# Products that nobody reads, between groups of natural scores in the first attention

## The chip, the core and the metric

The kernel runs on one core of a Trainium2 chip. The metric is the device time of one execution in microseconds (us). TensorE multiplies matrices, VectorE (DVE) and ScalarE (ACT) work elementwise and empty TensorE's banks, GpSimd (POOL) does side work. TensorE's clock is granted at one of two levels, 2.4 GHz (1.00 in the profile's clock column) or 1.2 GHz (0.50).

## What is computed

A network of one decoupled cross attention (text and image tokens) and one transformer block with self-attention, cross attention and a gated feed-forward part. Only the first attention matters here. For each of 4 batch elements with 512 rows, 160 columns and 20 heads of 8:

```python
q = heads(x @ W_q); k_t = heads(text @ W_k); v_t = heads(text @ W_v)   # 73 text tokens
probs_t = softmax(q @ k_t.T * scale)
text_out = probs_t @ v_t
k_ip = heads(ip @ W_k_ip); v_ip = heads(ip @ W_v_ip)                   # 4 image tokens
qsem = l2norm(probs_t @ text); sem = qsem @ l2norm(ip).T
probs_ip = softmax(q @ k_ip.T * scale + 0.5 * sem) * spatial_mask[:, None]
x = (text_out + probs_ip @ v_ip) @ W_out + b_out + x
```

The block after it (self-attention over 512 keys, cross attention, feed-forward) takes about four fifths of the time and isn't edited.

## The kernel before, in words

Every engine runs a list written out by hand; semaphores order them. TensorE's list is `opening()`, then 4 elements (`b` from 0 to 3) of 20 slots (`u` from 0 to 19, one per head), `first_slot(b, u)`, then the block.

To keep the softmax in range, each row needs the largest score of each head. `natural_scores(c, i)` (its product is line 1607) makes the scores of 128 rows (group `i` of 4) of all 20 heads of element `c` in banks 0 to 3: 20 small products of 32 rows and 78 columns. VectorE's `take_natural` (lines 1130 and 1131) takes the maxima and copies four columns, and raises `nat0_taken`; group `i` waits for the count of group `i - 1`, since both use banks 0 to 3. After the fourth group `turn_max0` (line 1681) transposes the maxima into bank 7, ScalarE copies them, and `scores0` (lines 1554 and 1556) can make the transposed scores of which ScalarE takes exponentials.

For element 0 the four groups stand one after another in `opening()`, with `ip_values` (line 1674) after the first. For elements 1 to 3 they are made ahead, in slots 11, 14, 15 and 16 of the element before. The other products of a slot: `gram_rows` (line 1570, two records of one product, in every slot, into bank 4 or 5), `sem_squares` (line 1583), `turn_extra` (1591), `query_lanes` (1528 to 1531, through `weight_columns`), `turn_heads` (1620), `project_first` (1629 and 1630). `emptied7` stands at the head of a slot and waits for whoever reads bank 7, the bank that passes from job to job. In `first_slot`, `after` means that a next element exists (`b` below 3), `past` that one went before (`b` above 0), and `c` is `b + 1`. `w0q` holds the query weights of the first attention in three parts (high, low, tail), 128 partitions and 640 columns each, of a 32-bit type whose products run in one pass.

Of the kernel before, what the change touches and what calls it, by code (L numbers as in the profile page):

```python
# [18 lines left out]
P = 128  # L19
BANK = 512  # L20
# [22 lines left out]
NG = H // GH  # L43
# [19 lines left out]
def build(nc, t):  # L63

    ctx = ExitStack()
    with ctx:
# [6 lines left out]
        def sig(name):  # L73
            return Signal(sem(name))
# [3 lines left out]
        bank = [scores[:, i, :] for i in range(8)]  # L78
# [19 lines left out]
        with ExitStack() as early:  # L98
            w0q = tuple(early.enter_context(nc.sbuf_tensor("w0q" + part, [P, H * LANE], F32R))
                        for part in ("_hi", "_lo", "_tail"))  # L100
# [125 lines left out]
        def qrep(b, j):  # L226
            return slots[NG * (b % 2) + j]
# [47 lines left out]
        krep_ready = sig("krep_ready")  # L275
# [110 lines left out]
        def element(b):  # L386
            return 0 <= b < B
# [1132 lines left out]
        def _(pe):  # L1520
            mm = nc.tensor.matmul

            def need_at(s, n):
                pe.wait_ge(s.handle, n)
# [69 lines left out]
            def natural_scores(b, i):  # L1594
                if i:
                    need_at(nat0_taken, RT * b + i)
                elif b:
                    need_at(e0_ready, 2 * NG * b - 2)
                if i == 1 and b:
                    need_at(e0_ready, 2 * NG * b)  # L1600
                if i == 0:
                    need_at(q0_ready, NG * (b + 1))
                    need_at(krep_ready, NG)
                rows = slice(i * P, (i + 1) * P)
                for j in range(NG):
                    for r in range(GH):
                        last = mm(bank[r][:, KT * j:KT * (j + 1)], qrep(b, j)[lane[r], rows],
                                  krep[lane[r], b, KT * j:KT * (j + 1)], start=True, stop=True)
                last.then_inc(nat0_mm.up(), 1)
# [60 lines left out]
            def ip_values(b, one):  # L1670
                need_at(vip_ready, b + 1)
                for m in range(2):
                    rows = slice(0, P if m == 0 else TAIL)
                    last = mm(one[0:LANE + H * NIP, 0:C], vipT[rows, m, :], w0out[rows, m * (1 + b % 3), :],
                              start=(m == 0), stop=(m == 1))
                last.then_inc(vout_mm.up(), 1)

            def turn_max0(b, one):
                need_at(nat0_taken, RT * (b + 1))
                for i in range(RT):  # L1680
                    last = nc.tensor.transpose(one[:, i * P:(i + 1) * P], nmx[:, i, :], ident[:, :])
                last.then_inc(m0_tr.up(), 1)

            def turn_squares(b, one):
# [2 lines left out]
                    last = nc.tensor.transpose(one[:, i * P:(i + 1) * P], sums[:, i * P:(i + 1) * P], ident[:, :])  # L1687
                last.then_inc(n2_tr.up(), 1)

            def opening():  # L1690
                pe.wait_ge(pool_const, POOL_CONSTS)
                turn_x(0, 0, bank[6])
                turn_x(0, 1, bank[7])
                pe.wait_ge(ctx_in, 16)
                for b in range(B):
                    for k in range(ET):
                        at = (b % 2 * ET + k) * NT
                        last = nc.tensor.transpose(bank[4 + b // 2][:, at:at + NT], ctxin[:, b, k * P:(k + 1) * P],
                                                   ident[0:NT, 0:NT])
                last.then_inc(ctx_tr.up(), 1)  # L1700
                need_at(x_done, 2)
                pe.wait_ge(w0_split, 1)
                for j in range(NG):
                    query_lanes(0, j, bank[j if j < 4 else 6])
                pe.wait_ge(rep_ready, 1)
                need_at(ctx_ready, 1)
                pe.wait_ge(const_ready, POOL_FILLS)
                for j in range(NG):
                    if j >= 3:
                        need_at(krep_ready, j - 2)  # L1710
                    one = bank[KEY_BANKS[j]]
                    for kind, lo, hi in ((0, 0, NTX), (1, NTX, NT)):
                        for k in range(ET):
                            last = mm(one[:, 0:B * NT].rearrange("p (b n) -> p b n", b=B)[:, :, lo:hi],
                                      krep_room[:, kind, k, j * P:(j + 1) * P], ctxT[:, :, k, lo:hi],
                                      start=(k == 0), stop=(k == ET - 1))
                    last.then_inc(krep_mm.up(), 1)
                pe.wait_ge(w0_rest_in, 16 * (len(w0_loads) - 2))
                need_at(ctx_ready, 2)
                need_at(krep_ready, 3)  # L1720
                prepare(0, bank[5])
                natural_scores(0, 0)
                need_at(q0_ready, NG)
                ip_values(0, bank[6])
                for i in range(1, RT):
                    natural_scores(0, i)
                turn_max0(0, bank[7])
                pe.wait_ge(rep_ready, 2)
                scores0(0, 0)
                need_at(prep_evac, 2)  # L1730
                need_at(ip_taken, 1)
                need_at(vout_ready, 1)
# [37 lines left out]
            def first_slot(b, u):  # L1770
                after, past = element(b + 1), element(b - 1)
                c = b + 1
                if u in (4, 8):
                    scores0(b, u // 4 + 1)
                gram_rows(b, u)

                if u in ((4, 8, 12, 16) if b == B - 1 else (5, 9, 13, 17)):
                    sem_squares(b, u // 4 - 1)
                if past and u == (0 if b == B - 1 else 1):
                    sem_squares(b - 1, NG - 1)  # L1780
                if u or b:
                    emptied7(*((b, u - 1) if u else (b - 1, SLOTS - 1)))
                if past and u == 0:
                    turn_extra(b - 1, 3, bank[7])
                if after and u == 1:
                    turn_x(c, 0, bank[7])
                if past and u == 2:
                    turn_extra(b - 1, 4, bank[7])
                if past and u == 3:
                    turn_squares(b - 1, bank[7])  # L1790
                if after and u == 3:
                    turn_x(c, 1, bank[6])
                if u in (4, 8, 13):
                    turn_extra(b, (4, 8, 13).index(u), bank[7])
                if after and u in (5, 6, 7, 9, 10):
                    if u == 5:
                        need_at(x_done, 2 * c + 2)
                    query_lanes(c, (5, 6, 7, 9, 10).index(u), bank[7])
                if after and u == 11:
                    prepare(c, bank[7])  # L1800
                if past and u in (12, 16):
                    turn_heads(b - 1, (12, 16).index(u), bank[7])
                if after and u == 14:
                    ip_values(c, bank[7])
                if after and u in (11, 14, 15, 16):
                    natural_scores(c, (11, 14, 15, 16).index(u))
                if after and u == 17:
                    turn_max0(c, bank[7])
                if past and u in (18, 19):
                    project_first(b - 1, u - 18, bank[7])  # L1810
                if u == 0:
                    scores0(b, 1)
                if u == 12:
                    scores0(b, NG - 1)
                if u == 18:
                    scores0(c, 0)

                if b == B - 1:
                    if u in (1, 5, 6, 7):
                        turn_rows(0, (1, 5, 6, 7).index(u), bank[7])  # L1820
                    if u == 9:
                        pe.wait_ge(weight_split, len(split_jobs))
                        queries(0)
                    if u in (10, 11):
                        value_part(0, 0, u - 10, bank[7])
                    if u == 14:
                        queries(1)
                    if u == 15:
                        keys(0)
                    if u == 17:  # L1830
                        keys(1)
                    if u == 18:
                        value_part(0, 0, 2, bank[2])
                        value_part(0, 0, 3, bank[3])
                    if u == 16:
                        need_at(e0_ready, 2 * NG * B)
                    if u >= 16:
                        leading_scores(0, u - 16)
# [445 lines left out]
```

## Time and profile before

| | us |
|---|---|
| median of 3 runs | 1220.57 |
| lowest, highest | 1219.15, 1221.03 |
| the profiled execution's own time | 1220.49 |
| its span, first to last instruction | 1218.8 |
| TensorE busy in it | 1121.5 (92%) |
| VectorE busy | 806.9 (66%) |
| ScalarE busy, GpSimd busy | 496.5 (41%), 496.4 (41%) |

The chain of waits followed back from the end lies on TensorE for 77% of the span and on VectorE for 13%. In the timelines below a row is: start, duration, engine, line, operation, what is written and read, shape and count, and in brackets the idle time of the engine before it with what ended it. Time counts from the first instruction. A matmul's record goes on after the next one has started, so the pace is read from the starts.

### The profile page before, as it was taken

The numbers are of one execution on the slowest core, as the hardware profiler recorded it, in microseconds if no ns is written. First come the engines' busy times: TensorE is split into PE (matmuls) and PEld (weight loads), VectorE is DVE, ScalarE is ACT, GpSimd is POOL, SyncE is SP. The second block draws the span as 40 slices with busy tenths as digits, with TensorE's granted clock in tenths as the row PEclk, the third lists the DMA queues.
The fourth block names the chain that finished last, engine by engine and source line by source line (L and its number), as shares of the span: only waits on it lengthen the run. The fifth ranks groups of instructions, "written<-read, shape, count | busy, mean of one in ns | idle before, by whom it ended". The sixth has DMA issues, their size and how long they took to land.

```text
span 1218.8 us, 18355 instructions
## 1 busy us (share of the span) xinstructions
PE 1121.5 (92%) x7156; PEld 695.1 (57%) x7156; DVE 806.9 (66%) x1561; ACT 496.5 (41%) x724; POOL 496.4 (41%) x288
## 2 busy tenths in 40 slices
PE   7689798898999999999999999998988999998898
PEld 5344444345555655556555565554555677776777
DVE  5464657676776676666776667665338787878583
ACT  2446364444445333443334433444234444344211
POOL 5424463407745444444544656445303423122000
PEclk9699898899999999999999999998998999999999
DMA  6010102000000000000000000001000000000001
GB/s 140 1 44 1 44 1 55 1 1 1 1 1 1 1 1 1 1 23 1 1 1 1 22 1 1 1 20 68 25 1 12 23 1 1 1 1 2 1 12 33
DMA packets 17716, 16.63 MB, mean 14 GB/s; under 512 B 4428, under 2 KB 15072, under 8 KB 17632
## 3 DMA queue, kind: packets, MB, share of 16 engines
q1 hardware_dynamic: 15200, 13.84, 4.3%
q10 hardware_dynamic: 2431, 1.63, 0.5%
q8 instruction: 58, 0.95, 0.3%
q14 instruction: 27, 0.21, 0.1%
HBM read 14.15 MB, written 1.31 MB: 13 GB/s over the span
## 4 chain that ended last, share of the span: by engine, by line
PE 77%; DVE 13%; issue 5%; ACT 3%; DMA 0%; POOL 0%; SPq 0%; POOLq 0%; DVEq 0%; ACTq 0%
PE scores L1935 10%; PE scores L1894 9%; PE scores L1528 5%; PE scores L1570 4%; PE scores L1876 4%; PE scores L2108 4%; PE scores L1898 3%; PE scores L1969 3%; PE scores L1530 3%; PE scores L1529 3%; PE scores L1531 3%; PE scores L2186 3%; PE scores L2174 3%; PE scores L2195 2%; PE scores L1948 2%
## 5 line engine op out<-in xcount | busy, mean ns | idle before, releaser
L1284 DVE TENSOR_REDUCE nmax<-scores 128x2 fp32r<-128x1024 f32 x160 | 195.5, 1222 | 63.8 <-PE scores L1876 63.6
L848 ACT ACTIVATE prob<-scores 128x1024 f32<-128x1024 f32 x108 | 105.5, 1025 | 157.3 <-PE scores L1898 157.3
L635 POOL TENSOR_TENSOR ksum<-prob 128x1024 f32<-128x1024 f32 x27 | 64.8, 2401 | 220.7 <-PE scores L1948 179.5
L687 ACT ACTIVATE attnT<-scores 13x512 f32<-13x512 f32 (+2 forms) x142 | 83.7, 589 | 174.2 <-PE scores L1935 79.6
L659 POOL TENSOR_TENSOR prob<-prob,inv 128x616 f32<-128x616 f32 x40 | 50.7, 1269 | 191.6 <-DVE inv L1445 191.6
L1935 PE MATMUL scores<-prob,vals 128*64 128x512 f32 x432 | 104.6, 605 | 0.0
L848 ACT ACTIVATE probT<-scores 128x1024 f32<-128x1024 f32 x52 | 50.9, 1025 | 79.1 <-PE scores L1898 79.1
L1894 PE MATMUL scores<-q_hi,k_hi 64*128 64x512 f32 x320 | 65.6, 403 | 10.7 <-issue 8.4
L1876 PE MATMUL scores<-k_hi,q_hi 64*128 64x512 f32 x320 | 72.2, 445 | 2.4 <-DVE nmax L1284 1.4
L1898 PE MATMUL scores<-mrow,ones_r 64*128 64x512 f32 x320 | 66.6, 408 | 7.8 <-DVE mrow L1290 7.7
L639 POOL TENSOR_TENSOR ksum<-ksum,prob 128x1024 f32<-128x1024 f32 x27 | 64.3, 2383 | 5.0 <-ACT prob L848 3.0
L687 ACT ACTIVATE heads_room<-scores 128x512 f32<-128x512 f32 x60 | 35.9, 598 | 74.8 <-PE scores L2186 48.7
L642 POOL TENSOR_TENSOR ksum<-ksum,prob 128x1024 f32<-128x1024 f32 x27 | 65.0, 2409 | 2.1
L635 POOL TENSOR_TENSOR ksum<-probT 128x1024 f32<-128x1024 f32 x13 | 31.3, 2404 | 84.3 <-PE scores L1948 84.3
L1894 PE MATMUL scores<-q_lo,k_hi 64*128 64x512 f32 x320 | 64.5, 395 | 0.0
L1894 PE MATMUL scores<-q_hi,k_lo 64*128 64x512 f32 x320 | 64.5, 395 | 0.0
L1043 DVE TENSOR_TENSOR probT<-scores,prob 73x512 f32<-73x512 f32 x60 | 40.9, 681 | 35.0 <-PE scores L1570 26.4
L602 POOL TENSOR_TENSOR q_rn<-n2g,minus_half 128x20 f32<-128x20 f32 (+1 forms) x7 | 53.6, 7659 | 9.2 <-DVE n2g L1073 9.2
L687 ACT ACTIVATE vals<-scores 128x512 f32<-128x512 f32 (+5 forms) x72 | 36.7, 511 | 39.0 <-PE scores L1850 14.3
L1935 PE MATMUL scores<-probT,vals 128*64 128x512 f32 x208 | 51.5, 617 | 0.0
L2174 PE MATMUL scores<-vals,heads_room 64*128 64x77 f32 x640 | 45.1, 280 | 5.5 <-DVE prob L1433 3.0
L1935 PEld LDWEIGHTS scores<-prob,vals 128*64 128x64 f32 x432 | 26.3, 136 | 41.4 <-issue 36.7
(331 smaller groups left out, 2620.5 us busy)
## 6 DMA issues: line engine op xcount, KB each, us to landing
resid<-x ACTq DMA_DIRECT2D x4, 320.0 KB, 5.8
w2v<-L_xattn_a_wv SPq DMA_DIRECT2D x1, 1280.0 KB, 7.2
w2k<-L_xattn_a_wk SPq DMA_DIRECT2D x1, 1280.0 KB, 5.7
out<-attnT SPq DMA_DIRECT2D x4, 320.0 KB, 2.5
wo<-L_xattn_a_wo SPq DMA_DIRECT2D x1, 800.0 KB, 5.1
w2o<-L_xattn_a_wo SPq DMA_DIRECT2D x1, 800.0 KB, 7.2
w_room<-L_xattn_a_wq SPq DMA_DIRECT2D x2, 320.0 KB, 3.2
w_room<-L_xattn_a_wq SPq DMA_DIRECT2D x8, 80.0 KB, 3.0
```

What stands on the lines that cost most here:

```text
L635: nc.gpsimd.tensor_tensor(total, a[:, 0:2 * BANK], a[:, 2 * BANK:4 * BANK], ALU.add)\
L639: nc.gpsimd.tensor_tensor(total, total, c[:, 0:2 * BANK], ALU.add).then_inc(ksum_step.up(), 1)
L642: nc.gpsimd.tensor_tensor(total, total, c[:, 2 * BANK:4 * BANK], ALU.add)\
L687: nc.scalar.activation(out, in_, ACT.Copy, scale=scale).then_inc(done.up(), 1)
L848: nc.scalar.activation(ring[(2 * g + c // 2) % 3][:, half:half + 2 * BANK], two, ACT.Exp)\
L1284: nc.vector.tensor_reduce(nmax[:, g % 2, i, 0:D1 + 1:D1], scores[:, 0:2, :], X, ALU.max, negate=True)\
L1528: mm(out, w[0][:, c], n_hi[:, n, :], start=True, stop=False)
L1876: last = mm(bank[h], q_hi[half, g % QK, i * P:(i + 1) * P], k_hi[half, g % QK, :], start=True, stop=True)
L1894: mm(out[h], k[half, g % QK, keys_c], q[half, g % QK, :], start=(n == 0), stop=False)
L1898: last = mm(out[h], ones_r[half, :], mrow[half, :], start=False, stop=True)
L1935: last = mm(bank[6][half, :], vals[:, c, (2 * p + h) * D1:(2 * p + h + 1) * D1], ring[(2 * g + c // 2) % 3][:, at:at + BANK], start=(c == ...
L2174: last = mm(bank[h][:, i * NT:(i + 1) * NT], qcol2[half, g % 2, i * P:(i + 1) * P], kT2[half, p, b * NT:(b + 1) * NT], start=True, stop=True)
```

## The change

A new helper `unread(one, n)` makes `n` products of 128 by 128 with 512 columns of the query weights (high part against low part) into a bank whose content nobody reads. Each starts and stops its own sum; none waits or raises a semaphore, and no other engine learns of them.

- In the opening, three of them into bank 4 after each of the four groups of natural scores; ahead of the first three stands a wait for `krep_ready`, which `natural_scores(0, 0)` has already waited for.
- In the slots, four of them into bank 7 behind the natural scores in slot 15 of elements 0, 1 and 2, and in slot 16 of element 0 alone.

```diff
+            def unread(one, n):
+                for _ in range(n):
+                    mm(one, w0q[0][:, 0:P], w0q[1][:, 0:BANK], start=True, stop=True)
+
             def opening():
...
                 natural_scores(0, 0)
                 need_at(q0_ready, NG)
                 ip_values(0, bank[6])
+                need_at(krep_ready, NG)
+                unread(bank[4], 3)
                 for i in range(1, RT):
                     natural_scores(0, i)
+                    unread(bank[4], 3)
                 turn_max0(0, bank[7])
...
                 if after and u in (11, 14, 15, 16):
                     natural_scores(c, (11, 14, 15, 16).index(u))
+                if after and (u == 15 or u == 16 and not past):
+                    unread(bank[7], 4)
                 if after and u == 17:
                     turn_max0(c, bank[7])
```

## Rows read from the trace of the kernel before

**Rows 1.** The page: TensorE's granted clock in 40 slices, in tenths.
```profile
PEclk9699898899999999999999999998998999999999
```

**Rows 2.** Busy time by stretch: stretch, length, five engines' busy time, clock, DMA share, GB/s.
```profile
29.36:49.84 20.48, 12.58 (x89) 7.01 (x89) 7.58 (x9) 4.73 (x7) 7.83 (x6) 0.50 0.00 1
...
87.39:94.21 6.82, 6.31 (x35) 3.07 (x36) 3.56 (x6) 0.98 (x3) 0.00 (x0) 0.50 0.01 3
...
131.76:138.59 6.83, 6.23 (x23) 2.44 (x24) 2.17 (x6) 2.63 (x3) 4.37 (x4) 0.50 0.18 45
...
189.79:193.20 3.41, 3.41 (x14) 1.14 (x18) 0.99 (x3) 1.23 (x2) 3.33 (x3) 0.50 0.00 0
...
203.44:206.85 3.41, 3.41 (x14) 0.70 (x10) 3.04 (x7) 0.59 (x1) 0.00 (x0) 0.50 0.00 0
...
230.75:237.57 6.82, 6.45 (x24) 2.31 (x25) 3.26 (x10) 1.61 (x2) 4.53 (x1) 0.50 0.00 0
...
647.17:650.59 3.42, 3.35 (x16) 2.79 (x18) 2.33 (x4) 1.02 (x1) 0.00 (x0) 0.50 0.00 0
...
1145.52:1148.93 3.41, 3.41 (x15) 3.41 (x15) 0.00 (x0) 0.00 (x0) 0.00 (x0) 0.50 0.02 5
```

**Rows 3.** The same view, from the end of the sixth fall on.
```profile
237.57:1218.80 981.23, 927.72 (x5928) 596.02 (x5926) 667.65 (x1264) 385.81 (x553) 388.35 (x205) 0.99 0.03 8
```

**Rows 4.** TensorE's timeline, the opening's natural scores and the first slots.
```profile
29.18 1.48 PE L1674 MATMUL scores<-w0out,vipT 128*112 128x160 f32 x4 [0.82 <-DVE vipT L1150]
30.83 0.86 PE L1607 MATMUL scores<-krep,q_hi 32*128 32x78 f32 x12 [0.16 <-DVE ksum L1131]
...
34.06 0.87 PE L1607 MATMUL scores<-krep,q_hi 32*128 32x78 f32 x12 [1.94 <-DVE ksum L1131]
34.72 0.63 PE L1607 MATMUL scores<-krep,q_lo 32*128 32x78 f32 x8
...
40.51 1.11 PE L1681 MATMUL scores<-ident,attnT 128*128 128x128 f32 x4 [1.94 <-DVE ksum L1131]
...
44.78 2.04 PE L1570 MATMUL scores<-prob,vals 128*128 128x512 f32 x2 [1.20 <-ACT prob L699]
...
50.25 1.02 PE L1570 MATMUL scores<-prob,vals 128*128 128x512 f32 x2
```

**Rows 5.** The same timeline: 512-column products of the query weights at the lower clock.
```profile
12.66 0.63 PE L1529 MATMUL scores<-n_hi,w0q_lo 128*128 128x512 f32 x1
13.09 0.63 PE L1530 MATMUL scores<-n_lo,w0q_hi 128*128 128x512 f32 x1
```

**Rows 6.** The same products at the higher clock.
```profile
58.43 0.40 PE L1529 MATMUL scores<-n_hi,w0q_lo 128*128 128x512 f32 x1
58.66 0.40 PE L1530 MATMUL scores<-n_lo,w0q_hi 128*128 128x512 f32 x1
```

**Rows 7.** TensorE's timeline, element 0: natural scores of slots 15 and 16, next element's scores.
```profile
85.21 0.31 PE L1607 MATMUL scores<-krep,q_lo 32*128 32x78 f32 x4 [0.98 <-DVE ksum L1131]
...
87.90 0.44 PE L1607 MATMUL scores<-krep,q_lo 32*128 32x78 f32 x4 [0.87 <-DVE ksum L1131]
...
95.01 0.51 PE L1554 MATMUL scores<-q_lo,krep 32*128 32x512 f32 x4
```

**Rows 8.** The same in element 1: natural scores of slot 16, and behind slot 18's product.
```profile
146.64 0.53 PE L1607 MATMUL scores<-krep,q_hi 32*128 32x78 f32 x12 [1.09 <-DVE ksum L1131]
...
150.75 0.53 PE L1629 MATMUL scores<-w0out,vals 128*128 128x160 f32 x2
```

**Rows 9.** The same in element 2, from slot 16's transposes on.
```profile
201.03 0.65 PE L1620 MATMUL scores<-ident,a0n_odd 128*112 128x128 f32 x4 [0.39 <-DVE a0n_odd L1115]
202.77 0.31 PE L1607 MATMUL scores<-krep,q_lo 32*128 32x78 f32 x4 [1.08 <-DVE w_room L1131]
...
208.47 0.53 PE L1629 MATMUL scores<-w0out,vals 128*128 128x160 f32 x2
```

**Rows 10.** TensorE's timeline, element 1, slot 12: the hole ahead of the second fall.
```profile
132.36 0.80 PE L1554 MATMUL scores<-k_lo,krep 32*128 32x512 f32 x4 [2.69 <-DVE ksum L1131]
```

## The prediction

> **What bounds the kernel now.** I read the clock line of the page first [rows 1]: TensorE is granted its full 2.4 GHz nearly everywhere, with weaker slices, most of them in the first fifth. Next the busy times by stretch, cut where the clock changes [rows 2]. There are six stretches at 1.2 GHz (0.50) in the first attention, 29.36 to 49.84 the longest, and five in the rest of the kernel, of which the first and the last stand there. In all of them but the first TensorE works almost without a pause (6.31 of 6.82 us, 3.41 of 3.41), so there the lower clock is paid in full. From 237.57 on TensorE is busy 927.72 of 981.23 us [rows 3]: it sets the pace, and what is gained or lost earlier is carried to the end. Then TensorE's timeline around the natural scores, to see what stands ahead of a fall: holes in which it waits for VectorE's maxima (1.94 us in each round of the opening [rows 4], 0.98 and 0.87 us ahead of slots 15 and 16 of element 0 [rows 7], 0.39 and 1.08 us in element 2 [rows 9], 2.69 us in slot 12 of element 1 [rows 10]). A hole does not always bring a fall: element 1 has holes of the same kind (1.09 us [rows 8]) and keeps its clock from 138.59 to 189.79.
>
> **The price of one product.** The nearest rows are products of the same weights with the same shape: they start 0.43 us apart at 1.2 GHz (12.66, 13.09 [rows 5]) and 0.23 us apart at 2.4 GHz (58.43, 58.66 [rows 6]). So three cost 1.29 or 0.69 us, four cost 1.72 or 0.92 us, and the wait ahead of the first three is already met. Only TensorE does anything, so no other queue is passed; behind the products in TensorE's queue stand the next natural scores or the next `gram_rows`, and behind those wait VectorE and ScalarE.
>
> **The opening.** The clock falls at 29.36 [rows 2], and the first three products come behind `ip_values`, whose record ends at 30.66 [rows 4]: too late to prevent the fall. The second group started at 30.83 with a hole of 0.16 us only. Three products at 0.43 us from about 30.5 end at 31.8, so this group is some 1.0 us late. The next three sets go into the holes of 1.94 us, 1.29 us each, and delay nothing; but every round keeps a hole of about 0.65 us. Does the clock come back? Every rise that I see stands behind work without a pause: at 49.84 behind the run that begins at 44.78 [rows 4], at 193.20 and 206.85 behind stretches busy 3.41 of 3.41 us [rows 2]. Rounds that still have a hole and are half small products of 78 columns are nearer to the stretch after 131.76, which worked 6.23 of 6.83 us and stayed low the longer time. So I take it that the opening stays at 1.2 GHz up to 49.84. The run that began at 44.78 then begins at 45.8 and has 4.0 us before 49.84, more than the unbroken work ahead of the other two rises, so I leave the rise where it is. Of 1.0 us of work at 1.2 GHz that then falls behind the rise half is paid back: the opening costs 0.5 us. Its bounds: 1.0 us if the rise comes late too, and a gain if the clock returns early (first rival).
>
> **Element 0, slots 15 and 16.** Four products in slot 15 take 0.92 us at 2.4 GHz and stand where a hole of 0.87 us was ahead of slot 16's group [rows 7]; what they delay, one `gram_rows`, had that hole ahead of it. Cost about 0.1 us. With the hole closed and four more products behind the next group, TensorE has work without a pause where the clock fell at 87.39, and I take the fall as gone. Before, the way from slot 16's natural scores to the point behind slot 18's `gram_rows` took 95.01 - 87.90 = 7.11 us [rows 7]. The same instructions in element 1, at 2.4 GHz, took 150.75 - 146.64 = 4.11 us [rows 8]. That is 3.0 us won, less 0.92 us for slot 16's products, which have no hole to hide in: -3.0 + 0.1 + 0.92 = -2.0 us. Bounds: 0.1 + 1.72 = +1.8 us if the fall stays, -3.0 us if VectorE's maxima were late anyway and hid the second set.
>
> **Elements 1 and 2, slot 15.** The 0.92 us lie ahead of holes of 0.39 and 1.08 us [rows 9] and 1.09 us [rows 8] whose ends VectorE sets: cost nothing, and 0.92 us each if those holes were closed by something else. In element 2 the clock fell at 203.44. The way from slot 16's group to behind slot 18's product took 208.47 - 202.77 = 5.70 us [rows 9] against 4.11 us in element 1 [rows 8]: -1.6 us if the fall goes, 0 if it stays. I take that it goes, as TensorE then works through most of the time from 198.8 to 201. Element 1 had no fall there and wins nothing.
>
> **The falls that are not touched.** 131.76, 189.79, 230.75 and the five later ones stand behind holes in which nothing is put. But from slot 16 of element 0 on everything comes earlier, and the rows show that the same kind of place may fall for 6.83 us (131.76) or for 3.41 us (189.79) or not at all. Work at 1.2 GHz costs half its busy time: between the two lengths lie (6.23 - 3.41) / 2 = 1.4 us [rows 2]. For 131.76, the first to be moved, I take the middle of 0 and -1.4, -0.7 us; for the seven others 0, with 1.7 us up or down for a step (half of 3.41), and say two to three such steps, 4 us, as the bound of what they do together.
>
> The sum against the profiled execution's own time, 1220.49 us (span 1218.8, median of the three runs 1220.57, 0.08 us from it): 1220.49 + 0.5 - 2.0 - 1.6 - 0.7 = 1216.7 us.
>
> **Rivals.** First, the opening wakes up. What speaks for it: the holes shrink from 1.94 to 0.65 us and the products are large. Against: the hole that remains, and 131.76. If the clock is at 2.4 GHz from about 33 us on, two rounds shrink from 3.23 us (30.83 to 34.06 [rows 4]) to 2.69 us (85.21 to 87.90 [rows 7]), -1.1 us; the way from the transposes at 40.51 to the first `gram_rows` at 44.78 [rows 4] is partly ScalarE's, about -1; the unbroken run from 44.78 to 50.25 halves, 5.47 / 2 = -2.7 us. With 1.0 us for the late second group that is -3.8 instead of +0.5: 1212.4 us. The page "TensorE: Matmul & The Clock Gate" of the Trainium skill, Part 1, says that the low clock is the default state and that activity releases it; by this rule the added activity alone would bring that result. The rows agree as far as each rise follows work, but 131.76 worked and had to go on at the low clock.
>
> Second, on the other side: the products do not hold the clock in the slots. The mechanism is one: a fall is decided before the four products of slot 15 are through, since the hole of 0.98 us ahead of slot 15's group stays as it was [rows 7], and the products of slot 16 then run at 1.2 GHz. Then the opening costs 1.0, slot 15 0.1, slot 16 four times 0.43, 1.72 us, and nothing comes back: 1220.49 + 2.8 = 1223.3 us. It decides as soon as the clock still falls near 87.4. For it: the hole of 0.98 us, a smaller product density around it. Against: slots 15 and 16 of element 1 had the same holes and no fall.
>
> Third, the slots go as forecast but the untouched falls take back one or two steps of 1.7 us, as any of them may become longer or a new one may come: about 1218.7 us, no difference that can be measured. Fourth, they take four such steps, 1216.7 + 6.8 = 1223.5 us: slower.
>
> **How the numbers follow.** Forecast (1214 to 1218) 0.51; the opening wakes (1210 to 1214) 0.17; the steps taken back (1218 to 1222) 0.20; the products do not hold the clock (1223.3) 0.08; four steps (1223.5) 0.04. A measurement of this kernel can tell about 0.2% from no change, 2.4 us: faster is below 1218.1, slower above 1222.9. So faster 0.51 + 0.17 = 0.68, same 0.20, slower 0.12. The range leaves out the two slow cases, 0.12, and the lowest part of the first rival, some 0.06: 1210.5 to 1222.0 us.
>
> **What would show it.** In the profile after: stretches by clock with the first fall still from 29.4 to about 49.8 us, the second group of the opening about 1 us later and the later rounds still 3.2 us apart; no 0.50 from slot 15 of element 0 to slot 12 of element 1; the way from slot 16's natural scores to the next element's first scores near 5.0 us (4.11 + 0.92) instead of 7.11; no fall in slots 16 and 17 of element 2. A rise before 40 us shows the first rival, a fall near 87 the second. The prediction is wrong above all if the rise in the opening moves, or if the later falls change by more than three steps.

## The result, and the profile after

| | before | after |
|---|---|---|
| median of 20 runs each, us | 1220.38 | 1216.83 |
| lowest, highest | 1216.06, 1221.95 | 1211.89, 1221.34 |
| the profiled execution's own time | 1220.49 | 1212.62 |
| its span | 1218.8 | 1210.9 |

The ratio is 0.9962, 95% interval 0.9952 to 0.9973: faster by 0.38%. The medians lie 3.6 us apart; predicted were 1216.7 us, 3.7 us less than before. The executions after spread over 9.5 us, those before over 5.9 us, and the profiled one is among the faster: its 7.9 us are not the gain of the median. The two must be kept apart below. Of six more executions of this kernel (`both_again` below) one was in a slow state, at 2114.59 us, and is left out there.

The page of the kernel after, TensorE's granted clock in 40 slices (before: [rows 1]):

```profile
PEclk9699999999999999999999999999998999998899
```

Its busy times by stretch, cut where the clock changes, with the columns of [rows 2]:

```profile
28.31:48.79 20.48, 17.21 (x98) 9.91 (x98) 8.03 (x10) 3.71 (x6) 8.28 (x6) 0.50 0.00 1
48.79:130.71 81.92, 70.70 (x468) 34.36 (x464) 47.79 (x87) 46.81 (x71) 39.32 (x25) 1.00 0.08 25
130.71:134.12 3.41, 3.41 (x18) 0.70 (x10) 1.14 (x3) 1.83 (x3) 3.33 (x3) 0.50 0.00 0
134.12:226.28 92.16, 78.45 (x537) 39.17 (x529) 65.39 (x152) 47.87 (x73) 39.45 (x17) 1.00 0.09 26
226.28:229.70 3.42, 3.42 (x10) 0.58 (x10) 1.14 (x5) 1.61 (x2) 3.04 (x1) 0.50 0.00 0
...
833.86:837.27 3.41, 2.84 (x14) 2.24 (x16) 1.65 (x2) 1.32 (x2) 0.00 (x0) 0.50 0.00 0
919.19:926.02 6.83, 6.51 (x28) 4.33 (x29) 6.28 (x17) 2.37 (x5) 1.46 (x2) 0.50 0.08 18
1110.34:1120.58 10.24, 8.44 (x27) 5.90 (x28) 6.26 (x18) 4.53 (x7) 3.56 (x4) 0.50 0.00 1
1134.23:1141.06 6.83, 5.70 (x22) 5.35 (x23) 1.60 (x7) 0.00 (x0) 0.00 (x0) 0.50 0.00 0
```

A fall is a stretch at 1.2 GHz, and its end is called a rise. The fall of the opening is still there, as long as before (20.48 us), only with TensorE busier in it (17.21 against 12.58 us). From 48.79 to 130.71 nothing falls: the 6.82 us of slot 16 in element 0 are gone. So are the falls at 189.79 and 203.44 of before; those at 131.76 and 230.75 are half as long. In the block behind, one fall of before (647.17) has no counterpart, one is shorter (3.41 us at 833), others are longer (10.24 and 6.83 us at 1110 and 1134).

TensorE's timeline after in the opening (before: [rows 4]); line 1693 is the new product:

```profile
28.58 1.65 PE L1674 MATMUL scores<-w0out,vipT 128*112 128x160 f32 x4 [0.82 <-DVE vipT L1150]
30.16 1.65 PE L1693 MATMUL scores<-w0q_lo,w0q_hi 128*128 128x512 f32 x3
31.74 0.86 PE L1607 MATMUL scores<-krep,q_hi 32*128 32x78 f32 x12
...
34.97 0.87 PE L1607 MATMUL scores<-krep,q_hi 32*128 32x78 f32 x12 [0.36 <-DVE ksum L1131]
...
41.42 1.11 PE L1681 MATMUL scores<-ident,attnT 128*128 128x128 f32 x4 [0.36 <-DVE ksum L1131]
...
45.69 2.04 PE L1570 MATMUL scores<-prob,vals 128*128 128x512 f32 x2 [1.19 <-ACT prob L699]
...
50.22 1.02 PE L1570 MATMUL scores<-prob,vals 128*128 128x512 f32 x2
```

From `ip_values` to the second group it now takes 31.74 - 28.58 = 3.16 us, before 30.83 - 29.18 = 1.65: 1.51 us late. The rounds are as far apart as before (34.97 - 31.74 = 3.23 us), with the hole down from 1.94 to 0.36 us. From `ip_values` to the last row it takes 21.64 us, before 50.25 - 29.18 = 21.07: 0.57 us of the delay are left.

The same view, slots 15 to 18 of element 0 (before: [rows 7]), slot 12 of element 1 [rows 10], slots 16 to 18 of element 1 [rows 8] and of element 2 [rows 9]:

```profile
85.17 0.31 PE L1607 MATMUL scores<-krep,q_lo 32*128 32x78 f32 x4 [0.98 <-DVE ksum L1131]
...
85.85 1.20 PE L1693 MATMUL scores<-w0q_lo,w0q_hi 128*128 128x512 f32 x4
86.89 1.02 PE L1570 MATMUL scores<-prob,vals 128*128 128x512 f32 x2
87.85 0.31 PE L1607 MATMUL scores<-krep,q_lo 32*128 32x78 f32 x4
...
88.53 1.21 PE L1693 MATMUL scores<-w0q_lo,w0q_hi 128*128 128x512 f32 x4
...
92.97 0.51 PE L1554 MATMUL scores<-q_lo,krep 32*128 32x512 f32 x4
...
130.32 0.50 PE L1554 MATMUL scores<-k_lo,krep 32*128 32x512 f32 x4 [2.67 <-DVE ksum L1131]
...
143.38 0.53 PE L1607 MATMUL scores<-krep,q_hi 32*128 32x78 f32 x12 [0.76 <-DVE ksum L1131]
...
147.49 0.53 PE L1629 MATMUL scores<-w0out,vals 128*128 128x160 f32 x2
...
196.60 0.60 PE L1620 MATMUL scores<-ident,a0n_odd 128*112 128x128 f32 x4
...
197.96 0.31 PE L1607 MATMUL scores<-krep,q_lo 32*128 32x78 f32 x4 [0.76 <-DVE w_room L1131]
...
202.06 0.53 PE L1629 MATMUL scores<-w0out,vals 128*128 128x160 f32 x2
```

In element 0 the four products fill the hole of 0.87 us exactly: slot 16's group starts 2.68 us behind slot 15's, before 2.69. The way from there to the next scores takes 92.97 - 87.85 = 5.12 us, before 7.11. In element 2 it takes 202.06 - 197.96 = 4.10 us, before 5.70; the hole of 0.39 us is gone and that of 1.08 is down to 0.76, so the products there cost nothing. In element 1 the way took 4.11 us before and after. (In the slots, "the way" is the one of the prediction, from slot 16's natural scores to the point behind slot 18's `gram_rows`.)

### The profile page after: what moved, and what is told of

It is laid out like the page before. It is cut to its first block, busy times and chain, and to the rows that moved or that the text cites. A ratio compares the mean times of both kernels' runs of the same rounds, so it can differ in the third digit from the quotient of the medians.

```text
span 1210.9 us, 18411 instructions
## 1 busy us (share of the span) xinstructions
PE 1121.6 (93%) x7184; PEld 697.1 (58%) x7184; DVE 806.8 (67%) x1561; ACT 496.5 (41%) x724; POOL 496.9 (41%) x288
## 4 chain that ended last, share of the span: by engine, by line
PE 76%; DVE 14%; issue 5%; ACT 3%; DMA 0%; POOL 0%; SPq 0%; POOLq 0%; DVEq 0%; ACTq 0%
PE scores L1945 10%; PE scores L1904 9%; PE scores L1528 5%; PE scores L1570 4%; PE scores L2118 4%; PE scores L1886 4%; PE scores L1908 3%; PE scores L1979 3%; PE scores L1529 3%; PE scores L2196 3%; PE scores L1530 3%; PE scores L1531 3%; PE scores L2184 3%; PE scores L2205 2%; PE scores L1958 2%
```

## Experiments

The ratios below are to the kernel before on the same chip, with their 95% intervals.

**The two places alone.** `opening_only` leaves out the slots' products, `slots_only` those of the opening.

```diff
 opening_only
-                if after and (u == 15 or u == 16 and not past):
-                    unread(bank[7], 4)
 slots_only
-                need_at(krep_ready, NG)
-                unread(bank[4], 3)
                 for i in range(1, RT):
                     natural_scores(0, i)
-                    unread(bank[4], 3)
```

> The twelve products of the opening alone, none in the slots. My theory (the opening stays at 1.2 GHz, its products only delay): the first stretch at 1.2 GHz as long as before, about 20 us; the second group of natural scores 1.5 us later against ip_values than before (measured in the changed kernel), about 0.6 us of that left once the clock is up; the fall in slot 16 of element 0 is back. 1221.0 us against 1220.4 before. Rival (the opening's products carry the gain): 1217 us. Rival (the opening wakes in some executions): a stretch that ends near 40 us, and a time 4 us lower.

> The slots' products alone (slot 15 of elements 0 to 2 and slot 16 of element 0), none in the opening. My theory: the whole gain is theirs, and without the 0.6 us of the opening 1216.2 us; the way from slot 16's natural scores of element 0 to the next element's first scores 5.1 us at the full clock. Rival (the opening's products carry part of it): 1219 us or more.

Measured: `opening_only` 1218.94 us, ratio 0.9991 (0.9978 to 1.0004); `slots_only` 1214.33 us, ratio 0.9945 (0.9928 to 0.9962). The gain is the slots', and 1214.33 lies 1.9 us below the 1216.2 expected for them. The opening alone moves nothing that can be told from no change, so neither my 1221.0 nor the rival's 1217 is borne out. Its stretch at the lower clock stayed, though TensorE worked without a pause from 30 to 33:

```profile
30.00:50.50 20.50, 17.50 (x99) 9.99 (x99) 7.28 (x9) 4.69 (x7) 7.56 (x5) 0.50 0.00 1
30.00:33.00 3.00, 3.00 (x20) 1.90 (x21) 1.11 (x2) 0.59 (x2) 2.92 (x2) 0.50 0.01 3
```

One thing in its timeline I had not expected. The hole ahead of slot 16 in element 0 is as before, and yet no fall came there in this execution:

```profile
88.94 0.31 PE L1607 MATMUL scores<-krep,q_lo 32*128 32x78 f32 x4 [0.88 <-DVE ksum L1131]
...
93.13 0.53 PE L1554 MATMUL scores<-q_lo,krep 32*128 32x512 f32 x4
```

The way takes 4.19 us, at 2.4 GHz throughout. Another fall came in its place, at 142.6, behind slot 16 of element 1. Whether the delay from the opening did this is not shown: it is one execution, and a fall need not come in every execution of one kernel. Of the five traces without slot 15's products in element 0, the three whose opening is as before fell at this place (`before`, `slot15_el1`, `slot15_el2`), the two with another opening did not (this one and `opening_held`).

**Slot 16's products.** `slot15_only` is `slots_only` without them.

```diff
-                if after and (u == 15 or u == 16 and not past):
+                if after and u == 15:
```

> Slot 15's products alone: nothing in the opening, nothing in slot 16 of element 0. Theory A (slot 15's products, which close the hole ahead of slot 16's group, are enough): no fall behind slot 16, the same way takes 4.2 instead of 5.1 us, 1215.3 us, 0.9 below the kernel with both. Theory B (slot 16's products are needed too): the fall comes one group later, in slots 16 to 18 of element 0, the way takes about 6 us or more, 1218 us.

Measured 1214.56 us, ratio 0.9943 (0.993 to 0.9957). Theory A on the trace: no fall there, and the way is 93.42 - 89.23 = 4.19 us, against 93.82 - 88.69 = 5.13 us in `slots_only`. Slot 16's products are 0.94 us on TensorE's path for nothing in these two executions; in the median the difference is lost in the scatter. TensorE's timeline of `slot15_only`, then of `slots_only`:

```profile
89.23 0.31 PE L1607 MATMUL scores<-krep,q_lo 32*128 32x78 f32 x4
...
93.42 0.53 PE L1554 MATMUL scores<-q_lo,krep 32*128 32x512 f32 x4
```

```profile
88.69 0.31 PE L1607 MATMUL scores<-krep,q_lo 32*128 32x78 f32 x4
...
93.82 0.51 PE L1554 MATMUL scores<-q_lo,krep 32*128 32x512 f32 x4
```

**Slot 15, one element at a time.** The condition is `b == 0`, 1 or 2 with `u == 15`. Element 1 is the control: holes of the same kind, no fall there in the trace of before.

```diff
-                if after and u == 15:
+                if b == 0 and u == 15:
```

> Slot 15's four products in element 0 alone. Theory (the gain is that of the falls removed, place by place): the fall behind slot 16 of element 0 goes, 3.0 - 0.1 = 2.9 us, ratio 0.9976; the fall in slot 12 of element 1 may shorten by up to 1.4 us, ratio down to 0.9965. Rival (products anywhere do the same): equal to the other two.

> The same in element 1 alone, where the trace of before has holes of the same kind but no fall. Theory: no gain and no cost, the holes of 0.39 and 1.09 us hide them; ratio 1.000 within 0.0015. Rival (any products in these holes gain, or any added work moves the later falls to better places): 0.9975.

> The same in element 2 alone. Theory: the fall behind slot 16 of element 2 goes, 1.6 us, ratio 0.9987; all three elements together measured 0.9943, 7.0 us, of which this leaves 2.4 us to falls that only move. Rival: no gain alone, 1.000, since the fall moves into element 3.

| products in | median, us | ratio | interval |
|---|---|---|---|
| element 0 | 1218.12 | 0.9977 | 0.9968 to 0.9985 |
| element 1 | 1220.60 | 0.9994 | 0.9981 to 1.0007 |
| element 2 | 1217.27 | 0.9972 | 0.9961 to 0.9982 |

Element 0 gives what was worked out, 0.23% or 2.8 us. Element 1 gives nothing that can be told from no change, as expected. Element 2 gives 3.4 us, twice the 1.6 of its own fall, and bears out neither expectation. Its busy times by stretch, in one execution (1218.74 us, the slowest of its eight):

```profile
194.90:276.70 81.80, 70.45 (x398) 35.67 (x390) 62.75 (x149) 39.22 (x59) 16.88 (x4) 1.00 0.08 21
276.80:280.20 3.40, 3.40 (x16) 2.74 (x18) 1.02 (x1) 1.02 (x1) 0.18 (x1) 0.50 0.00 0
```

The fall of element 3 (230.75 before [rows 2], 6.82 us) is gone with it, though no product was put there; another came at 276.8. In this execution falls ahead of the products differ from before as well (3.41 instead of 6.83 us in slot 12 of element 1, a new one at 147.07), so this trace alone does not show the cause. The three gains, 0.23 + 0.06 + 0.28 = 0.57%, are that of all three together, 0.57%, each uncertain by some 0.1%.

The thirteen traces, one execution each and those of the runs below among them, say more together. Counted are those in which the clock fell between slot 15's natural scores and 1 us behind the start of slot 16's:

| slot 15 of | without its products | with them |
|---|---|---|
| element 0 | 3 of 5 fell | 1 of 8 fell (`held_slot15`) |
| element 1 | 3 of 5 fell | 1 of 8 fell (`held_slot15_12`) |
| element 2 | 5 of 5 fell | 0 of 8 fell |

So 11 of 15 against 2 of 24: the products hold the clock nearly always. Element 1 is a weaker control than it seemed. Its place fell in `opening_only` (142.59), `opening_held` (140.10) and `slot15_el2` (147.07); the trace of before is one of the two without a fall there. By an estimate from these rows, three falls in five executions at some 1.6 us each (as in element 2) are 1 us or 0.08%, which the interval of `slot15_el1` allows. The fall of element 3 came in all five traces without element 2's products (6.8 us in four, 3.4 us in one); with them it was gone in five of eight, 3.4 us long in two and 6.8 us in one. That supports that it goes along more often than not; why it does is not shown.

**Could the opening be kept at the full clock?** `opening_held` has no slot products, and moves those of the opening ahead of the fall.

```diff
                 natural_scores(0, 0)
+                unread(bank[4], 5)
                 need_at(q0_ready, NG)
                 ip_values(0, bank[6])
-                need_at(krep_ready, NG)
-                unread(bank[4], 3)
                 for i in range(1, RT):
                     natural_scores(0, i)
-                    unread(bank[4], 3)
+                    unread(bank[4], 5)
                 turn_max0(0, bank[7])
+                unread(bank[4], 3)
                 pe.wait_ge(rep_ready, 2)
                 scores0(0, 0)
...
                 need_at(vout_ready, 1)
+                unread(bank[4], 3)
```

> No slot products. In the opening five products right behind the first group of natural scores, ahead of ip_values and so ahead of the fall at 29.4, five behind each other group, three behind turn_max0 and three behind the first scores0, all in bank 4. Theory (the opening stayed low because its products came behind the fall and were too few to lift the clock; put ahead of it they keep it at 2.4 GHz, where a group's round takes 2.7 us and five products 1.2 us of a hole of 1.9): no stretch at 1.2 GHz from 28 to 50 us, the first gram_rows some 2 us earlier than before and the run behind it at double pace, 4 to 5 us in all: 1216 us. Rival (a hole ahead of each group brings the fall whatever stands between): the fall stays near 29 or comes some us later, and the products then take 0.43 us each: 1221 to 1224 us.

Measured 1214.49 us, ratio 0.9945 (0.9933 to 0.9957). The fall did not stay away: it came 5 us later and was half as long. Within it TensorE was busy for 10.20 of 10.20 us, and the clock stayed at 1.2 GHz all the while. Its busy times by stretch:

```profile
28.00:34.30 6.30, 5.34 (x70) 3.97 (x69) 4.27 (x9) 1.01 (x4) 6.21 (x4) 1.00 0.01 1
34.30:44.50 10.20, 10.20 (x66) 7.07 (x62) 3.65 (x4) 0.60 (x1) 3.51 (x3) 0.50 0.01 2
```

From the second group to the third `gram_rows` it took 48.80 - 31.34 = 17.46 us, before 50.25 - 30.83 = 19.42 [rows 4]: 2.0 us are the opening's own. The rest of the 6.7 us is put down to falls that moved (no fall near 87 in this trace, 3.41 us at 225.44 for 6.82 at 230.75 before); no run separates it. The time came out 1.5 us below my 1216, with only 2.0 us for the reason given.

**All holes.** `held_slot15` has seven products instead of five behind groups 1 to 3 and four behind `scores0`, and slot 15's; `slot15_12` has slot 15's and eight more in slot 12 of elements 1 and 2; `held_slot15_12` has all of these. `both_again` is the changed kernel beside them.

```diff
 held_slot15, against opening_held (and slot 15's products)
-                    unread(bank[4], 5)
+                    unread(bank[4], 7)
...
-                unread(bank[4], 3)
+                unread(bank[4], 4)
 slot15_12, against slot15_only
+                if after and past and u == 12:
+                    need_at(gp_ready, H * b + u)
+                    need_at(ext_evac, H * b + u)
+                    unread(bank[5], 8)
                 if u == 12:
                     scores0(b, NG - 1)
```

> The changed kernel itself once more, beside the next ones. My theory (the opening's products cost 0.5 to 1.5 us on top of slot 15's and 16's): 1216.5 us, ratio 0.996, above slot 15's products alone (0.9943 measured). Rival (the two kernels differ only by the scatter of the clock from execution to execution): ratio 0.9945, as with the slots alone.

> Slot 15's products, and eight more in slot 12 of elements 1 and 2, in the hole of 2.7 us ahead of scores0, in bank 5 once its last readers are through. Theory (a fall is brought by the hole ahead of it, and a hole filled with products that end before it does costs nothing): no fall in slot 12 of elements 1 and 2, which took 1.4 us in one and 0 to 1.7 us in the other; the row behind the hole starts no later; 1214.56 - 2 = 1212.5 us, ratio 0.993. Rival (falls of elements 1 and 2 only move to a later place): ratio 0.9943 as without.

> Slot 15's products, and the opening kept at the full clock: five products behind the first group of natural scores, ahead of ip_values, seven behind each other group (they fill the hole of 1.9 us at 2.4 GHz with 1.6 us), three behind turn_max0, four behind the first scores0. With five behind each group the clock fell at 34.3 for 10.2 us instead of 20.5. Theory (seven are enough, the gains of the two places add up): no stretch at 1.2 GHz from 28 to 50 us; the opening gives 5 us, slot 15 some 4 us of which one may be lost in the moved falls: 1211 us, ratio 0.992. Rival (the gains overlap, since the moved falls take back one of them): 1214 us, ratio 0.9945.

> All three places: the opening kept at the full clock, slot 15, slot 12. Theory (they add up): no stretch at 1.2 GHz between 16 and 220 us; 1209.5 us, ratio 0.9905, the fastest of all. Rival (no more than with two of them): 1211 us or more.

| kernel | median, us | ratio | interval |
|---|---|---|---|
| `both_again` (five executions) | 1213.93 | 0.9951 | 0.9936 to 0.9967 |
| `slot15_12` | 1211.50 | 0.9916 | 0.9904 to 0.9929 |
| `held_slot15` | 1208.58 | 0.9897 | 0.9880 to 0.9915 |
| `held_slot15_12` | 1208.34 | 0.9899 | 0.9885 to 0.9914 |

Now the opening is held: in `held_slot15` no stretch of it is at 1.2 GHz.

```profile
28.00:50.00 22.00, 20.43 (x193) 12.73 (x191) 11.27 (x18) 8.81 (x15) 9.90 (x7) 1.00 0.00 1
```

Its timeline has the second and third group 2.69 us apart with no hole left, and the way measured above is 45.77 - 31.29 = 14.48 instead of 19.42 us: 4.9 us won, as worked out.

```profile
31.29 0.53 PE L1607 MATMUL scores<-krep,q_hi 32*128 32x78 f32 x12 [0.39 <-DVE ksum L1131]
...
31.98 1.89 PE L1693 MATMUL scores<-w0q_lo,w0q_hi 128*128 128x512 f32 x7
33.98 0.53 PE L1607 MATMUL scores<-krep,q_hi 32*128 32x78 f32 x12
...
42.67 1.10 PE L1570 MATMUL scores<-prob,vals 128*128 128x512 f32 x2
...
45.77 1.02 PE L1570 MATMUL scores<-prob,vals 128*128 128x512 f32 x2
```

The same kernel shows slot 15's products failing in element 0: the clock fell 0.2 us after the first of them had started, behind the hole of 0.98 us ahead of slot 15's natural scores, and they took their time at 1.2 GHz.

```profile
81.41 1.91 PE L1693 MATMUL scores<-w0q_lo,w0q_hi 128*128 128x512 f32 x4
```

```profile
81.60:85.00 3.40, 3.40 (x10) 1.50 (x9) 1.75 (x2) 0.00 (x0) 0.00 (x0) 0.50 0.25 62
```

In `slot15_12` the hole of slot 12 in element 1 holds eight products and is down from 2.69 (before [rows 10]) to 0.84 us; TensorE's timeline, then the busy time of the stretch that has no fall any more:

```profile
127.52 2.08 PE L1693 MATMUL scores<-w0q_lo,w0q_hi 128*128 128x512 f32 x8
130.43 0.51 PE L1554 MATMUL scores<-k_lo,krep 32*128 32x512 f32 x4 [0.84 <-DVE ksum L1131]
```

```profile
51.80:263.40 211.60, 187.36 (x1171) 93.06 (x1171) 141.95 (x296) 113.39 (x173) 85.20 (x43) 1.00 0.08 21
```

Slot 12 adds 0.27% to slot 15, and the opening held adds 0.46%. Together they do not add up: that would be 0.9870, and the kernel with all three (0.9899) cannot be told from `held_slot15` (0.9897). Its time is near the 0.9905 expected, but not for the reason given, no stretch at 1.2 GHz from 16 to 220 us: in its profiled execution the clock fell in slot 15 of element 1, with its products in it, and in element 3:

```profile
133.30:136.70 3.40, 3.40 (x14) 2.20 (x11) 3.31 (x6) 0.00 (x0) 0.00 (x0) 0.50 0.00 2
136.70:218.60 81.90, 72.42 (x469) 36.01 (x467) 56.37 (x134) 44.87 (x67) 37.55 (x16) 1.00 0.08 21
218.60:225.40 6.80, 6.17 (x23) 2.02 (x24) 3.24 (x10) 1.61 (x2) 4.78 (x1) 0.50 0.00 0
```

`held_slot15` is faster than both kernels of the study by more than the intervals; `both_again` (0.9951) cannot be told from `slots_only` (0.9945), so the cost of the opening's twelve products, 0.57 us on the trace, stays unconfirmed in the medians.

## Why the prediction was right or wrong, point by point

- *The bound.* Right. From the end of the last fall in the first attention the kernel took 981.2 us before and after (237.57 and 229.70 to the end): what was won earlier was carried through. The count of six falls there left out one more, from 12.3 to 15.7 us, ahead of the natural scores; the sum does not use it.
- *The opening stays at 1.2 GHz.* Right, 20.48 us again; the first rival, that it wakes (1212.4 us), did not come true. But the reason given, that the holes left in the rounds keep the clock low, is not borne out. TensorE was busy without a pause for 2.90 of 2.90 us from 30.00 and for 3.00 of 3.00 in `opening_only`, and the clock did not rise; in `opening_held` it stayed low through 10.20 of 10.20 us, with no hole at all. Work without a pause, as the profile counts it, stood ahead of the rises read here (2.84 us of it ahead of the one at 837.27 in the kernel after), but the 10.20 us show that it does not settle the matter. What decides is not shown. The Trainium skill ("TensorE: Matmul & The Clock Gate", Part 1) says that activity releases the low clock. In this plain form the measurements do not agree with it: the added products were activity, up to 10.20 us without a pause, and the clock did not come back with them. What did work was to keep it from falling (`held_slot15`).

```profile
30.00:32.90 2.90, 2.90 (x24) 1.98 (x23) 0.17 (x2) 0.59 (x2) 2.81 (x3) 0.50 0.00 0
```

- *What the opening costs.* The delay of the second group was mis-sized, 1.0 us for a measured 1.51: the three products take 31.74 - 30.16 = 1.58 us to the next group, not 1.29, and start where `ip_values` has all but ended. The rise came 3.1 us into the run that begins at 45.69 (before, 5.1 us into the one from 44.78), so most of the delay was paid back at the full clock: 0.57 us were left, near the 0.5 forecast. Here two misses offset each other, a delay half again as long and a rise 0.9 us earlier in that run than the 4.0 us taken; the agreement is luck. The hole left in each round is 0.36 us, not 0.65, for the same reason.
- *Element 0.* Forecast -2.0 us. From slot 15's group to the next scores 92.97 - 85.17 = 7.80 us, before 95.01 - 85.21 = 9.80. Right to the term: the hole hid the first four, the second four were paid in full. One part of the mechanism was wrong: the second four were taken as part of what keeps the clock, and `slot15_only` has no fall here without them.
- *Elements 1 and 2.* Forecast 0 and -1.6 us; 4.11 us in element 1 before and after, and 5.70 to 4.10 us in element 2. Right for the places, though "element 1 had no fall there" held for that trace and not for the place. That element 2's products alone would give 3.4 us was not foreseen.
- *The falls that are not touched.* Taken as -0.7 us for the one at 131.76 and 0 for the others. This is the term that failed. In the profiled execution it was far more. From slot 12's scores in element 1 to the group in slot 16, 143.38 - 130.32 = 13.06 us against 146.64 - 132.36 = 14.28: -1.2; the fall at 189.79 went and that at 230.75 was halved. The edited places gave +0.57 - 2.0 - 1.6 = -3.0 us of this execution's 7.9 (0.6 more lie ahead of the opening's scores, where everything starts that much earlier); the rest, some 4.2 us, is the untouched falls'. In the runs, the slots' products alone gave 0.55% (0.38 to 0.72), 6.7 us, where 2.0 + 1.6 + 0.7 = 4.3 were forecast for them. That the median came out at 1216.83, 0.1 us from 1216.7, is partly luck: this term was mis-sized, it scatters by several us, and the 9.5 us between the fastest and the slowest run after are larger than the effect.
- *The second rival*, products that do not hold the clock, did not come true in either trace of the kernel after. But what it describes, a fall behind the hole ahead of slot 15's natural scores in spite of the products, does occur: in element 0 in `held_slot15` (at 81.62) and in element 1 in `held_slot15_12` (at 133.30), 2 of 24 places.

That the untouched falls differ between executions of one kernel can be read from the changed kernel's second profile (`both_again`, 1213.59 us), where the last three falls take some 6.8, 3.4 and 3.4 us instead of 6.83, 10.24 and 6.83:

```profile
923.50:930.30 6.80, 6.68 (x24) 4.30 (x26) 5.63 (x17) 2.28 (x4) 2.62 (x4) 0.50 0.00 1
1118.10:1121.50 3.40, 3.40 (x13) 2.78 (x12) 2.11 (x6) 2.44 (x3) 1.63 (x2) 0.50 0.01 2
1138.60:1142.00 3.40, 3.40 (x15) 3.40 (x14) 0.00 (x0) 0.00 (x0) 0.00 (x0) 0.50 0.00 0
```

## What to carry to other kernels

Where TensorE's granted clock falls behind short holes, products that nobody reads can hold it, if they stand ahead of the fall and end before the hole does: then they cost nothing that could be measured, and a fall removed gives back nearly half of its busy time (2.9 us of 6.31 in element 0, 1.6 of 3.41 in element 2). Behind a fall, a few of them are only a delay: three in each hole of the opening did nothing, while sets of five or seven, the first put ahead of the fall and more behind the last group, gave 2.0 and 4.9 us. Place and number were changed together there, so which of the two matters is open. Price such a change place by place from the rows, but keep a separate, wide term for the falls elsewhere, which move with everything that comes earlier or later; take the median of many runs, and never read the gain from one profiled execution.

## What the runs showed that was not expected

- The same hole need not bring a fall: with the opening's products alone, the hole of 0.88 us ahead of slot 16 of element 0 brought none in the profiled execution, where the hole of 0.87 us before had brought one of 6.82 us.
- A fall removed in one place often goes with the next one: with element 2's products the fall of element 3 was gone in five of eight traces and always there without them; alone they gave 3.4 us for an expected 1.6.
- TensorE can be busy for 10.20 of 10.20 us at 1.2 GHz, with small products and large ones in turn, without the clock rising (`opening_held`).
- Products in the hole are no guarantee: with four of them in slot 15 the clock still fell in 2 of 24 places, where it fell in 11 of 15 without them.
